# Retention layer and mixture of experts: two more expert slots planned ahead of the last plan

## The diff under test

- After chunk 6 is chosen, its totals are summed on TensorE too, and DVE plans two more slots ("mid", slots 5 and 6) from the counts of chunks 0 to 6. The last plan then has 16 slots, not 18.
- The weights of all five early slots are issued before their rows. The two mid slots have two more weight buffers and are worked off after the early ones, interleaved with the transposes of the first late slots.
- Each early slot's store has a semaphore of its own.
- GpSimd's additions of the early residuals wait for the last plan. On DVE, the first early slot is finished before two register loads, and chunk 6's rows are scaled after the four gates of chunk 7, where before they were scaled after two.
- On TensorE, the first layers of early slots 0 and 1 both stand ahead of the ranking of chunk 7.

```diff
-LATE = SLOTS - EARLY
+MID = B
+AHEAD = EARLY + MID
+LATE = SLOTS - AHEAD
...
         # SyncE
             sp.wait_ge(early_plan, 1)
-            load_early_weights(0)
-            load_early_weights(1)
+            for a in range(EARLY):
+                load_early_weights(a)
...
             for g in range(EARLY):
                 load_rows(g, first[g])
-            for a in range(2, EARLY):
+            sp.wait_ge(mid_plan, 1)
+            for a in range(EARLY, AHEAD):
                 load_early_weights(a)
-            sp.wait_ge(plan_done, 1)
-            first = [first_row(EARLY)]
+            first = [first_row(g) for g in range(EARLY, AHEAD)]
             for b in range(B):
                 sp.wait_ge(pay_out_6[b], 16)
+            for g in range(EARLY, AHEAD):
+                load_rows(g, first[g - EARLY])
+            sp.wait_ge(plan_done, 1)
+            first = [first_row(AHEAD)]
...
-                elif g == LOADS:
-                    sp.wait_ge(early_stored, 16 * EARLY)
+                elif g >= LOADS:
+                    sp.wait_ge(early_stored[g - LOADS], 16)
...
         # GpSimd
-                for a in range(EARLY):
+                pool.wait_ge(plan_done, 1)
+                for a in range(AHEAD):
                     early_rows(a)
...
         # ScalarE
                 copy_x2(n, bankB)
+                early_input(0, experts[0])
                 copy_logits(n, bankB)
-                for a in range(4):
+                for a in range(1, 4):
                     early_input(a, experts[a])
                 early_hidden(0, experts[0])
                 early_input(4, experts[4])
-                for a in range(1, EARLY):
+                early_hidden(1, experts[1])
+                act.wait_ge(mid_plan, 1)
+                for a in range(EARLY, AHEAD):
+                    experts.append(act.value_load(expert_i[0:1, a:a + 1], min_val=0, max_val=E - 1))
+                for a in range(2, EARLY):
+                    early_hidden(a, experts[a])
+                for a in range(EARLY, AHEAD):
+                    early_input(a, experts[a])
+                for a in range(EARLY, AHEAD):
                     early_hidden(a, experts[a])
...
         # TensorE
                 rank_tokens(n - 1, bankA)
+                totals(bankA[:, 256:256 + E])
...
                 logits(n, bankB)
+                early_first(0)
                 for a in range(2, 4):
                     early_turn(a)
-                early_first(0)
+                early_first(1)
                 rank_tokens(n, bankA)
                 totals(bankC[:, 0:E])
-                early_first(1)
                 early_turn(4)
                 early_second(0)
                 for a in range(1, EARLY):
-                    if a + 1 < EARLY:
-                        early_first(a + 1)
+                    early_first(a + 1) if a + 1 < EARLY else early_turn(EARLY)
                     early_second(a)
...
-            turn_rows(0)
-            turn_rows(1)
+            early_turn(EARLY + 1)
+            for a in range(EARLY, AHEAD):
+                early_first(a)
+            for k in range(MID):
+                turn_rows(k)
+                early_second(EARLY + k)
...
         # VectorE, last_step
                 gate(n, 0)
+                mid_blocks()          # 2 small operations
                 gate(n, 1)
-                scale_rows(n - 1, None, rows_6)
+                mid_ends()            # 3
                 gate(n, 2)
                 gate(n, 3)
+                scale_rows(n - 1, None, rows_6)
                 place_tokens(n - 1, bankA, place=to_row_6)
+                mid_passed()          # 4
                 add_last_residual(n)
                 token_stats(n)
+                plan_mid()            # 3
                 choose(n)
                 normalise_tokens(n)
                 scale_rows(n, n - 1)
                 place_tokens(n, bankA, n - 1)
+                blocks_done()         # 4
...
             eng.wait_ge(plan_done, 1)
+            finish_early(0)
             late_experts = [late_expert(k) for k in range(2)]
-            for a in range(EARLY):
+            for a in range(1, EARLY):
                 finish_early(a)
...
             for k in range(2):
                 take_rows(k, late_experts[k])
+                finish_early(EARLY + k)
```

More of the change, by code:

```diff
@@ L195, in preln_retention_moe_kernel @@
         b1_cur = sb("b1_cur", [P, RING, FC])
-        early_w = cst[:, C_KEY.start:C_KEY.start + 2 * EARLY * F].rearrange("p (i a n) -> p i a n", i=2, a=EARLY)
-        early_xT = state[:, :, :].rearrange("p b n -> p (b n)")[:, 0:EARLY * P].rearrange("p (a t) -> p a t", a=EARLY)
-        early_resid = rot_q[:, :, :].rearrange("p b n -> p (b n)")[:, 0:EARLY * HID].rearrange("p (a d) -> p a d", a=EARLY)
+        early_at = [C_KEY.start + 2 * F * a for a in range(EARLY + 1)] + [C_ROT.start]
+        early_w = [cst[:, c:c + 2 * F].rearrange("p (i n) -> p i n", i=2) for c in early_at]
+        early_xT = state[:, :, :].rearrange("p b n -> p (b n)")[:, 0:AHEAD * P].rearrange("p (a t) -> p a t", a=AHEAD)
+        early_resid = rot_q[:, :, :].rearrange("p b n -> p (b n)")[:, 0:AHEAD * HID].rearrange("p (a d) -> p a d", a=AHEAD)
         prob_flat = prob[:, :, :, :].rearrange("p b r n -> p (b r n)")
         early_hid = prob_flat[:, 0:2 * F].rearrange("p (a c t) -> p a c t", a=2, c=FC)
-        early_out = prob_flat[:, 2 * F:2 * F + EARLY * HID].rearrange("p (a d) -> p a d", a=EARLY)
-        early_y_bank = [bankU[1][1], bankU[0][0], bankB, bankC, bankU[1][1]]
+        early_out = prob_flat[:, 2 * F:2 * F + AHEAD * HID].rearrange("p (a d) -> p a d", a=AHEAD)
+        early_y_bank = [bankU[1][1], bankU[0][0], bankB, bankC, bankU[1][1], bankC, bankU[1][1]]
+        early_turned = [(bankU[1][1] if a == 1 else bankD)[:, P * (a == 3):P * (a == 3) + P] for a in range(AHEAD)]
         early_h_bank = [bankU[0][1], bankU[1][0]]
@@ L266, in preln_retention_moe_kernel @@
         y_mm, eo_done, resid_done = (sem(n) for n in ("y_mm", "eo_done", "resid_done"))
-        early_plan, totals_read = sem("early_plan"), sem("totals_read")
-        early_w_in = [sem(f"early_w_in{a}") for a in range(EARLY)]
+        early_plan, mid_plan, totals_read = sem("early_plan"), sem("mid_plan"), sem("totals_read")
+        early_w_in = [sem(f"early_w_in{a}") for a in range(AHEAD)]
         early_zT, early_xT_done, early_h, early_hid_done = (
             sem(n) for n in ("early_zT", "early_xT_done", "early_h", "early_hid_done"))
-        early_y, early_resid_done, early_out_done, early_stored = (
-            sem(n) for n in ("early_y", "early_resid_done", "early_out_done", "early_stored"))
+        early_y, early_resid_done, early_out_done = (
+            sem(n) for n in ("early_y", "early_resid_done", "early_out_done"))
+        early_stored = [sem(f"early_stored{a}") for a in range(AHEAD)]
         block = ctx.enter_context(nc.Block())
@@ L334, in load_early_weights @@
                 e = sp.value_load(expert_i[0:1, a:a + 1], min_val=0, max_val=E - 1)
-                sp.dma_start(early_w[:, 0, a, :], w1_in[:, ds(e * F, F)]).then_inc(early_w_in[a], 16)
-                sp.dma_start(early_w[:, 1, a, :], w2_in.rearrange("p e c d -> p (e c d)")[:, ds(e * F, F)]).then_inc(early_w_in[a], 16)
+                sp.dma_start(early_w[a][:, 0, :], w1_in[:, ds(e * F, F)]).then_inc(early_w_in[a], 16)
+                sp.dma_start(early_w[a][:, 1, :], w2_in.rearrange("p e c d -> p (e c d)")[:, ds(e * F, F)]).then_inc(early_w_in[a], 16)
             sp.wait_ge(early_plan, 1)
-            load_early_weights(0)
-            load_early_weights(1)
+            for a in range(EARLY):
+                load_early_weights(a)
             first = [first_row(g) for g in range(EARLY)]
@@ L345, in _ @@
                 load_rows(g, first[g])
-            for a in range(2, EARLY):
+            sp.wait_ge(mid_plan, 1)
+            for a in range(EARLY, AHEAD):
                 load_early_weights(a)
-            sp.wait_ge(plan_done, 1)
-            first = [first_row(EARLY)]
+            first = [first_row(g) for g in range(EARLY, AHEAD)]
             for b in range(B):
                 sp.wait_ge(pay_out_6[b], 16)
+            for g in range(EARLY, AHEAD):
+                load_rows(g, first[g - EARLY])
+            sp.wait_ge(plan_done, 1)
+            first = [first_row(AHEAD)]
+            for b in range(B):
                 sp.wait_ge(pay_out[b], 16 * (NC - 1))
-            for g in range(EARLY, SLOTS):
-                k = g - LOADS - EARLY
+            for g in range(AHEAD, SLOTS):
+                k = g - LOADS - AHEAD
                 if k >= 0:
                     sp.wait_ge(e_out[k % RING], 16 * (k // RING + 1))
-                elif g == LOADS:
-                    sp.wait_ge(early_stored, 16 * EARLY)
-                load_rows(g, first[0] if g == EARLY else first_row(g))
+                elif g >= LOADS:
+                    sp.wait_ge(early_stored[g - LOADS], 16)
```

(91 more changed lines are left out.)

## What the kernel has to compute

```python
# x: (2, 1024, 128).  H=8 heads, D=64, V=128;  E=8 experts, F=512
x = x + retention(layernorm(x), Wq, Wk, Wv, Wg, Wo, gn_weight, gn_bias)
x = x + moe(layernorm(x), centroids, ln_g, ln_b, W1, b1, W2, b2)

def moe(x):                                   # 2048 tokens of 128
    assign = argmax(x @ centroids.T)          # one expert for each token
    xn = layernorm(x) * ln_g[assign] + ln_b[assign]
    h = relu(xn @ W1[assign] + b1[assign])    # 128 -> 512
    return x + h @ W2[assign] + b2[assign]    # 512 -> 128
```

## The kernel as it stood

| what | value |
|---|---|
| median of 3 runs | 284.27 us (283.99 to 284.3) |
| the profiled execution's own time | 285.34 us |
| its span in the trace | 283.5 us |
| mean granted TensorE clock | 0.991 |
| PE busy | 268.5 us, 95% of the span |
| DVE busy | 227.3 us, 80% |
| ACT busy | 161.7 us, 57% |
| POOL busy | 168.7 us, 59% |

### Profiler output for the unedited kernel

The page is one execution under the profiler, slowest core; times in us unless marked ns, Lnnn a source line. Parts: engine busy times, 40 slices in busy tenths (PEclk is TensorE's granted clock), DMA queues, the critical chain, the costliest instruction groups (busy, mean ns, idle before and its releaser), DMA issues. The chain is left out here.

```text
span 283.5 us, 7282 instructions
## 1 busy us (share of the span) xinstructions
PE 268.5 (95%) x2379; PEld 247.1 (87%) x2379; DVE 227.3 (80%) x807; ACT 161.7 (57%) x391; POOL 168.7 (59%) x175
## 2 busy tenths in 40 slices
PE   7999999999999999999999999999999889899990
PEld 6778878989998999899988999998898779899990
DVE  4889879997977696879678887878698883899980
ACT  3860675487339725962685467438727466666630
POOL 3574528853995298349727971996076458454552
PEclk9999999999999999999999999999999979999998
DMA  6999999999970001000100000010040484353200
GB/s 189 327 408 349 388 383 386 383 385 374 429 311 5 0 2 40 0 0 0 38 0 0 16 22 1 2 39 2 0 150 1 121 276 115 107 155 83 67 17 0
DMA packets 20797, 39.53 MB, mean 139 GB/s; under 512 B 2449, under 2 KB 8596, under 8 KB 20384
## 3 DMA queue, kind: packets, MB, share of 16 engines
q1 hardware_dynamic: 19264, 35.95, 36.5%
q0 software_dynamic: 1504, 3.22, 3.3%
HBM read 17.70 MB, written 21.92 MB: 140 GB/s over the span
## 5 line engine op out<-in xcount | busy, mean ns | idle before, releaser
L396 POOL TENSOR_TENSOR yT<-yT,sg 128x512 f32<-128x512 f32 x27 | 34.6, 1303 | 46.2 <-ACT yT L562 37.8
L543 ACT ACTIVATE z<-bankU,small 128x128 f32<-128x128 f32 x124 | 45.5, 487 | 24.5 <-POOL small L385 24.5
L380 POOL TENSOR_TENSOR small<-small,half_row 128x8 f32<-128x8 f32 (+2 forms) x28 | 39.1, 1395 | 24.5 <-DVE small L1106 9.3
L562 ACT ACTIVATE yT<-bankU,gn 128x256 f32<-128x256 f32 x64 | 30.0, 574 | 13.7 <-PE bankU L770 13.7
L1103 DVE BATCH_NORM_STATS2 st_u<-bankU 128x6 f32<-128x128 f32 x128 | 26.9, 283 | 7.2 <-PE bankU L833 7.0
L833 PE MATMUL bankU<-v_sb,prob 128*128 128x128 f32 x256 | 32.6, 281 | 0.0
L833 PEld LDWEIGHTS bankU<-v_sb,prob 128*128 128x128 f32 x256 | 29.9, 192 | 1.8
L506 POOL DMA_INDIRECT out<-sg,w_raw x18 | 17.5, 970 | 17.3 <-DVE sg L1444 17.0
L812 PE MATMUL bankA<-wo,yT 128*128 128x128 f32 x224 | 26.2, 276 | 0.0
L812 PEld LDWEIGHTS bankA<-wo,yT 128*128 128x128 f32 x224 | 25.6, 192 | 0.0
L555 ACT ACTIVATE sg<-bankD 128x512 f32<-128x512 f32 (+1 forms) x8 | 4.8, 598 | 33.2 <-PE bankD L702 33.2
(11 more groups left out here) (252 smaller groups left out, 763.8 us busy)
## 6 DMA issues: line engine op xcount, KB each, us to landing
bucket<-fill SPq DMA_DIRECT2D x8, 2112.0 KB, 20.7
w<-in_w SPq DMA_DIRECT2D x2, 2048.0 KB, 17.8
w_raw<-bucket SPq DMA_DIRECT2D x23, 132.0 KB, 2.3
cst<-in_w SPq DMA_DIRECT2D x10, 256.0 KB, 3.4
cst<-in_constants SPq DMA_DIRECT2D x1, 2304.0 KB, 12.1
w_raw<-in_wqkvg SPq DMA_DIRECT2D x6, 256.0 KB, 4.5
bucket<-fill SPq DMA_DIRECT2D x1, 924.0 KB, 18.7
cst<-in_constants SPq DMA_DIRECT2D x2, 384.0 KB, 5.3
```

What stands on the lines that cost most here:

```text
L380: return pool.tensor_tensor(out_ap, in_ap, half_row[:, 0:in_ap.shape[1]], ALU.pow)
L396: pool.tensor_tensor(y, y, sg[:, ds(n % 2, 1), 2 * j:2 * j + 2, :].rearrange("p a h n -> p (a h n)"), ALU.mult).then_inc(y_done, 1)
L543: a = act.activation(z[:, b, h * V:(h + 1) * V], bankU[b][h % 2][:, (h // 2) * V:(h // 2 + 1) * V], ACT.Identity, scale=rs_u[:, b, h:h + 1 ...
L562: a = act.activation(yT[:, h, :], bankU[j // 2][j % 2][:, (h % 2) * 256:(h % 2) * 256 + 256], ACT.Identity, scale=gn[:, 0, h:h + 1], bias= ...
```

## A guess before measuring

TensorE was taken to bound the late pipeline, so only filled idle time gains: -0.9 - 0.65 + 0.5 (VectorE's delay) + 0.3 (new gaps among mid slots) = about -0.8 us. Likeliest 283.4 us, range 281.9 to 284.8.

## Timing with the edit

Change in run time: -0.38%.

| what | before | changed |
|---|---|---|
| median of 20 runs each | 284.39 us (283.84 to 287.65) | 283.5 us (283.19 to 284.91) |
| ratio changed / before | | 0.9962, 95% interval 0.9946 to 0.9977 |
| the profiled execution's own time, span | 285.34 us, 283.5 us | 283.33 us, 281.5 us |
| mean granted clock in it | 0.991 | 0.994 |

The medians differ by 0.89 us, the profiled spans by 2.0 us. The profile of before caught one of that kernel's longer runs (285.34 against a median of 284.39), so its trace alone overstates the gain. The interval of the ratio is clear of 1: the changed kernel is faster, by about 0.4%.

A forecast was written before the change was run, and what follows sets the result against it.

The forecast's parts named there:

- TensorE bounds the late pipeline, two slots fewer take 3.8 us off, and the same work returns, so the gain is idle time filled: TensorE, busy 30.00 of 30 us from 245 to 275: late slots take 1.9 us each, mid slots about the same.
- Moving slot 1's first layer fills about 0.9 us of idle time: TensorE from 225 to 245 us, idle 2.6 us: slot 1's first layer ahead of the ranking fills about 0.9 us.
- The mid slots cover 0.65 us in front of the first late matmul: TensorE, just ahead of the first late matmul: the mid slots fill 0.65 us of idle time there.
- VectorE's twelve operations make the residual and the choice 0.7 to 0.9 us later, 0.5 us of it felt: VectorE, ahead of chunk 7's choice: twelve small operations and later scaling delay it 0.7 to 0.9 us, 0.5 us not hidden.
- The half clock may shift or shrink; counted as nothing: TensorE between 225 and 245 us, partly at granted 0.50, a burst taking 1.96 us instead of 1.06: counted as nothing.
- The strongest way to slower, TensorE waiting for late plan and rows: Choice to late rows over 1.5 us later, TensorE waiting, half clock prolonged: about 285.2 us; slower overall had chance 0.16.

The follow-up runs named there:

- mid slots alone: The changed kernel with the early first layers in the order of before, all four transposes in one bank; 285.01 us, ratio 1.0013, at full clock 284.47 us.

## Review

### Why the prediction came out, and which of its terms were wrong

The prediction was 283.4 us with a gain of about 0.8 us; measured were 283.5 us and a ratio of 0.9962 (0.9946 to 0.9977), about 1.1 us. The forecast of "faster" held, but the size came out partly by luck. The sum had 1.55 us of idle time filled in two places, where about 0.6 us was found, and 0.5 us lost to VectorE's delay, where nothing was lost; two gains that it didn't have, just behind the first late slot and from the half clock, made up the rest.

**The main cause.** The gain has two parts. First, at full clock the late pipeline starts sooner once the lost slots are counted out: on one chip the changed kernel took 283.49 us and the full-clock runs of the kernel before 284.25 us, which is 0.76 us. This needs both halves of the change. On another chip, with the new order of TensorE's early first layers alone, the full-clock time was 284.58 us against 284.48 us of before; with everything but that order, the mid slots above all, it was 284.47 us (seven runs, 283.73 to 285.09 us). Second, the kernel before had a mean granted clock under 0.992 in 30 of 77 runs, and those took about 1.3 us longer (285.52 against 284.25 us on the first chip). In a run of this kind that was profiled (285.34 us), part of the early slots ran at half of the 2.4 GHz clock (granted 0.50). None of the changed kernel's 32 runs was under 0.992. On the first chip 7 of 22 runs of before were of this kind, so this part is 7/22 x 1.27 = 0.4 us of the mean. It comes with the order: with the order alone no run of 12 showed it, nor any of 12 with the order and one late load moved, while with everything but the order 5 of 12 did. Why the order does it stays open.

**Where the full-clock part comes from**, read from one trace each, in us, with 3.8 us taken off for two late slots of 1.90 us each where there are mid slots. "First" and "third late first layer" are the first expert layers of the first and the third late slot:

| kernel | last residual to slot 4's second layer | from there to the first late layer | from there to the third late first layer | sum |
|---|---|---|---|---|
| before, full clock | 12.59 | 2.02 | 4.12 | 18.73 |
| before, with three spare matmuls in idle time | 12.59 | 2.02 | 3.45 | 18.06 |
| order alone | 12.33 | 2.02 | 4.55 | 18.90 |
| mid slots alone | 13.14 | 1.73 | 3.37 | 18.24 |
| both | 12.33 | 1.71 | 3.38 | 17.42 |

From the third late first layer on, all of them run alike, at 1.90 us a slot. The last column but one is the one that varies: without mid slots TensorE stood 0.92 us for the third late slot's rows in one trace of the same order, not at all in another and 1.36 us with the new order, and the stretch took 3.45 to 4.55 us. With mid slots and the new order it took 3.37 or 3.38 us in three traces. The order's lead is 0.26 us; in the one trace without mid slots it is lost again in the longer wait. The mid slots shorten the start of the late pipeline by 0.4 to 1.0 us, but without the order they lose 0.55 us of it ahead of slot 4, where the early rows are loaded 2 us later (225.00 against 222.76 us). With both, neither loss is in the trace. By the table the gain is 0.6 or 1.3 us, by which trace of the old order is taken, and the medians' 0.76 us lies between. So that both halves are needed is shown by the medians; the reason is read from single traces.

Step by step:

- *TensorE bounds the late pipeline, two slots fewer take 3.8 us off, and the same work returns, so the gain is idle time filled.* Right for the full-clock part. From slot 4's second layer to the first late layer it now takes 5.51 us, where it took 2.02: the two mid slots came back as 3.5 us, with one new gap of 0.28 us among them where the prediction had about 0.3 us.
- *Moving slot 1's first layer fills about 0.9 us of idle time.* Mis-sized: 0.26 us at full clock (12.59 to 12.33 us). TensorE is 1.2 us earlier with its first burst (1.98 us after the residual, before 3.16), but then waits 0.61 us for ScalarE's rectifying of slot 0, which had been hidden. This is the term that missed by most.
- *The mid slots cover 0.65 us in front of the first late matmul.* There it was 0.3 us (2.02 to 1.71 us); up to 0.74 us more came just behind, between the first and the third late first layer (4.12 or 3.45 to 3.38 us), which the prediction hadn't looked at.
- *VectorE's twelve operations make the residual and the choice 0.7 to 0.9 us later, 0.5 us of it felt.* Wrong. The residual came at 226.11 us, where the kernel before had 225.95 and 226.24 us in two profiles, and the choice began 2.38 us after it in both kernels. One of VectorE's gates (a multiplication of 128x512) took 0.69 us instead of 1.15, clear of GpSimd's addition, with which it had overlapped; that paid for two of the operations, and the rest fitted into VectorE's idle 1.07 us. Before, then changed:

```profile
220.39 2.30 DVE L1114 TENSOR_TENSOR yT<-yT,sg 128x512 f32<-128x512 f32 x2
```

```profile
220.48 1.17 DVE L1142 TENSOR_TENSOR yT<-yT,sg 128x512 f32<-128x512 f32 x1
...
222.16 0.69 DVE L1142 TENSOR_TENSOR yT<-yT,sg 128x512 f32<-128x512 f32 x1
```

- *The half clock may shift or shrink; counted as nothing.* This term was put at nothing and measured 0.4 us of the mean gain. A stretch at a granted 0.50 in the one profile at hand should have raised the question of how often it occurs. The Trainium skill, "TensorE: Matmul & The Clock Gate", Part 1, says of a kernel's start that the number of slow matmuls there is run-variable, the same kernel showing different counts. No run here bears on the start; what varied from run to run was a stretch in mid-kernel, with a mean clock under 0.992 in 30 of 77 runs.
- *The strongest way to slower, TensorE waiting for late plan and rows.* It didn't happen: in the changed kernel no late transpose waited for rows. Reading four row numbers ahead of the first late load, so that this load left later, cost 0.7 us at full clock without mid slots (285.26 against 284.58 us, three runs) and nothing in the median with them (283.39 against 283.49 us), though two of those nine runs took 284.24 and 284.75 us. Each pair is from two chips.

**What stays open.** That one wait for rows bounds the kernel at full clock without mid slots was tried on top of the new order and fell: with the third late load sent out sooner on ScalarE's queue the wait of 1.36 us was gone from the trace and the median stayed (284.51 against 284.58 us). Several limits (the next load, ScalarE's and VectorE's hand-overs) lie within a few tenths of each other; they weren't separated. Nor were the parts that came with the mid slots: GpSimd's additions held back until the last plan, the early weights ahead of the rows, a semaphore for each early store. Whether it is the idle time ahead of 230 us that sets off the half clock was tried with three spare matmuls put into it; one of 12 runs showed it then, but a series of the kernel before beside it had only two of 12, and the ratio, 0.9985 (0.9965 to 1.0004), isn't clear of 1. With the new order and the first late load 1.6 us later, 8 of 11 runs were under 0.992, and the profiled one ran at half clock behind 241 us, after TensorE had waited 1.04 us for rows; with the order alone, a wait of 1.36 us two late slots further on went without it. So idle time of that size alone doesn't decide it.

### What to carry to other kernels

Before a trace is read for a prediction, look at the granted clock in the stretch, and at the mean clocks of several runs: a profile can be of the rarer kind of run, and a new order of the same work can win by that alone. Where the handover between two stages has several limits close together, taking one away can bring nothing; here it was independent work put in front of the second stage that gave slack to its loads. Two halves of a change can each measure as nothing and still be worth 0.8 us together.

### What the runs showed that had not been expected

- VectorE's last two operations of the late plan had taken 0.49 and 0.63 us. The second ran beside GpSimd's additions, which began at 234.97 us, the first beside GpSimd's indirect store (233.99 to 234.96 us) and, by the records, ended before them. With the additions held back until the plan was done the two took 0.16 us each. Before, then changed:

```profile
234.34 0.49 DVE L1398 TENSOR_TENSOR row_i<-rot_sin 1x18 int32<-1x18 f32 x1
234.86 0.63 DVE L1399 TENSOR_SCALAR expert_i<-rot_sin 1x18 int32<-1x18 f32 x1
```

```profile
235.02 0.16 DVE L1472 TENSOR_TENSOR row_i<-rot_sin 1x16 int32<-1x16 f32 x1
235.21 0.16 DVE L1473 TENSOR_SCALAR expert_i<-rot_sin 1x16 int32<-1x16 f32 x1
```

  The Trainium skill, "GPSIMD Engine Reference", Specifications, says that GpSimd shares its SBUF interfaces with VectorE, with contention for VectorE instructions of two SBUF inputs or in a 2-port mode. The gate of 128x512, which reads two tensors, agrees: 1.15 us beside an addition, 0.69 us without. Of the two operations here the first reads two tensors and the second one; whether that ran in a 2-port mode no row shows. It brought no time here: the late rows' loads waited for the stores to the bucket, not for the plan.
- The stores of chunk 5's rows, issued at 218.5 and 219.9 us in both kernels, landed a median of 2.5 us after their issue in the kernel before and 3.5 us in the changed one, the slower of the two 4.4 us, so the early rows were loaded from 224.49 us on. The ten weight loads that now stand ahead had left the DMA engines idle by 218 us (share 0.00 from 218 to 220 us). Why the store took longer wasn't found.
- A register read and a row load on SyncE's queue come 1.09 us apart, the load itself at 0.33 us; four reads in a row held the first load back by 1.6 us.
